# Causal mask of the second half of the key scores: a third product in PSUM in place of GpSimd's selects

## What was changed

For the second half (h = 1) GpSimd makes no selects. TensorE adds a third product to each bank, with the constant `row_mask` (a large negative number where the query comes before the key) as weights and the identity, repeated over the bank's diagonal blocks, as the moving operand: 256 columns in a bank of steps u = 0 and 1, 512 in one of step u = 2. The second context product waits for ScalarE's exponents alone. The first half stays as it was.

```diff
-        ready = sb("ready0", [P, 1 + 8])
+        ready = sb("ready0", [P, 1 + 4])
...
-                    pool.wait_ge(s["ready"], 1 + 8 * b)
+                    pool.wait_ge(s["ready"], 1 + 4 * b)
                     for q in range(KEY_PAIRS):
                         gp, u = q // 3 % 2, q % 3
-                        if u >= 1:
+                        if u >= 1 and q < HALF:
...
                     def context(h):
 
-                        pe.wait_ge(s["masked"], 1 + KEY_PAIRS * b + HALF * h + HALF)
+                        if h == 0:
+                            pe.wait_ge(s["masked"], 1 + HALF * b + HALF)
+                        else:
+                            pe.wait_ge(s["probs"], 1 + KEY_PAIRS * (b + 1))
...
                         for n, r in enumerate(rows):
                             o = RING[2 * slot + n]
                             moving = m["shift"][r, h, 2 * u:2 * u + 2, 0:T] if u < 2 else m["shift"][r, h, :, T:3 * P]
-                            ins = pe.matmul(o[:], m["ones_at"][r, :], moving, start=False, stop=True)
+                            ins = pe.matmul(o[:], m["ones_at"][r, :], moving, start=False, stop=h == 0)
+                            if h == 1:
+                                o = o[:].rearrange("p (j q) -> p j q", j=2 if u < 2 else 4)[:, :, 0:P]
+                                ins = pe.matmul(o, m["row_mask"][:], m["ident_bf"][:].unsqueeze(1).broadcast_to(
+                                    [P, o.shape[1], P]), start=False, stop=True)
                         ins.then_inc(s["key_scores"], 1)
```

## What the kernel has to compute

```python
q = _apply_rope((x @ Wq).reshape(b, t, 32, 8).transpose(0, 2, 1, 3))
k = _apply_rope((x @ Wk).reshape(b, t, 8, 8).transpose(0, 2, 1, 3))
v = (x @ Wv).reshape(b, t, 8, 8).transpose(0, 2, 1, 3)
k, v = jnp.repeat(k, 4, axis=1), jnp.repeat(v, 4, axis=1)
scores = jnp.einsum('bhqd,bhkd->bhqk', q, k)
scores = jnp.where(causal, -jnp.inf, scores)
attn = jax.nn.softmax(scores / jnp.sqrt(jnp.float32(8)), axis=-1)
ctx = jnp.einsum('bhqk,bhkd->bhqd', attn, v)
...
x = x + s * g          # s: attention, g: silu of the feed-forward; then the second layer
```

## The kernel as it stood

| what | value |
| --- | --- |
| median of 3 runs | 1124.34 us (1120.31 to 1127.26) |
| profiled execution, its time | 1126.49 us |
| profiled execution, its span | 1124.8 us |
| TensorE busy | 968.5 us (86%) |
| VectorE busy | 669.1 us (59%) |
| ScalarE busy | 428.9 us (38%) |
| GpSimd busy | 315.3 us (28%) |
| of it affine_select | 82.3 us in 96 instructions |
| chain that ended last: TensorE's share | 28% |

### One profiled run, no edit

One profiled execution on the slowest core, in us unless ns is written; L12 is line 12 of the kernel. 1 busy time (PEld: TensorE's weight loads), 2 busy tenths in 40 slices (PEclk: granted clock), 3 DMA queues, 4 the chain that ended last, 5 costly groups with the idle time before them and its releaser, 6 DMA issues. The chain is left out here.

```text
span 1124.8 us, 18443 instructions
## 1 busy us (share of the span) xinstructions
PE 968.5 (86%) x5164; PEld 606.6 (54%) x5204; DVE 669.1 (59%) x1674; ACT 428.9 (38%) x854; POOL 315.3 (28%) x559
## 2 busy tenths in 40 slices
PE   1976798898898898898898895399999999999997
PEld 0842454554554554554554552276776667677665
DVE  7486472572662572572662665376867667686772
ACT  2325235335334334335334333134443343443333
POOL 4014225125234225125234216412212211222000
PEclk9675899999999998999999996599999999999999
DMA  8621011111111110111111115101101110110000
GB/s 282 242 83 70 28 48 31 47 48 37 40 46 34 40 48 28 47 48 37 39 46 37 44 35 169 54 25 43 34 28 34 33 29 29 42 34 28 20 10 11
DMA packets 36750, 59.32 MB, mean 53 GB/s; under 512 B 7073, under 2 KB 30689, under 8 KB 36209
## 3 DMA queue, kind: packets, MB, share of 16 engines
q1 hardware_dynamic: 28224, 26.59, 7.2%
q0 software_dynamic: 6864, 18.75, 6.3%
q10 hardware_dynamic: 1632, 13.63, 3.1%
HBM read 41.45 MB, written 16.91 MB: 52 GB/s over the span
## 5 line engine op out<-in xcount | busy, mean ns | idle before, releaser
L745 PE MATMUL bank<-large,expert_work 128*128 x316 | 152.0, 604 | 6.0 <-issue 4.4
L1246 DVE TENSOR_SCALAR expert_work<-bank 128x256 f32<-128x256 f32 x79 | 33.6, 425 | 169.4 <-PE bank L745 169.4
L1201 DVE TENSOR_REDUCE nmax<-ring 128x2 f32<-128x512 f32 (+1 forms) x192 | 119.8, 683 | 2.0 <-PE ring L639 1.2
L869 ACT ACTIVATE shared<-ring 128x1024 f32<-128x1024 f32 x96 | 95.4, 1025 | 49.5 <-PE ring L697 31.6
L905 ACT ACTIVATE expert_work<-expert_work 128x256 f32<-128x256 f32 x79 | 32.9, 417 | 171.3 <-DVE expert_work L1246 171.3
L1629 PE MATMUL bank<-xnT,large 128*128 128x256 f32 (+1 forms) x384 | 92.9, 381 | 0.0
L386 POOL DMA_INDIRECT rows_in<-normed_rows,rows_no x79 | 82.9, 1049 | 15.5 <-issue 8.7
L765 PE MATMUL bank<-w,expert_work 128*128 x316 | 87.1, 400 | 0.0
L382 POOL COPY rows_no<-block_tokens 128x1 uint32 (+1 forms) x79 | 15.6, 198 | 246.4 <-PE bank L576 233.5
L466 POOL TENSOR_SCALAR_AFFINE_SELECT shared<-shared 128x512 f32<-128x512 f32 (+1 forms) x96 | 82.3, 873 | 0.0
L745 PEld LDWEIGHTS bank<-large,expert_work 128*128 128x128 f32 x316 | 58.3, 193 | 44.4 <-issue 38.9
(11 more groups left out here) (265 smaller groups left out, 2059.4 us busy)
## 6 DMA issues: line engine op xcount, KB each, us to landing
expert_rows<-expert_work SPq DMA_DIRECT2D x79, 128.0 KB, 1.8
large<-in_w ACTq DMA_DIRECT2D x2, 4096.0 KB, 18.4
w<-in_w ACTq DMA_DIRECT2D x2, 2048.0 KB, 10.8
attention_rows<-s_sb SPq DMA_DIRECT2D x9, 256.0 KB, 2.1
large<-attention_rows SPq DMA_DIRECT2D x9, 256.0 KB, 3.4
normed_rows<-w SPq DMA_DIRECT2D x8, 256.0 KB, 18.0
out_x<-dout SPq DMA_DIRECT2D x8, 256.0 KB, 2.2
shift<-nmaxT SPq DMA_DIRECT2D x96, 6.0 KB
```

The source lines that it names most:

```text
L745: ins = pe.matmul(HB[:], rowsT[:, c * P:(c + 1) * P], w1[:, c, bass.ds(e * 2 * I, 2 * I)], start=False, stop=(c == KC - 1))
L869: act.activation(dst, PAIR[slot].rearrange("p (g n) -> p g n", g=2), ACT.Exp, scale=float(HD0) ** -0.5).then_inc(s["probs"], 1)
L1201: V.tensor_reduce(dst, src, AX.X, ALU.max, negate=True).then_inc(s["row_max"], 1)
L1246: V.tensor_scalar(gate, HB[:, 0:I], LIMIT, 0.5, ALU.min, ALU.mult).then_inc(s["gate_in"], 1)
```

## Forecast, written ahead of the run

The prediction took TensorE to bound the six middle batches, with the selects on the path only in the first and last. Its terms, 12 + 5 - 5.8 - 4 = 7 us more on 1124, gave 1131 us; it predicted 1130 us, range 1117 to 1141.

## On the chip

New time over old: 1.0359, so slower.

The changed kernel takes 1161.07 us (median of 4 runs, 1155.97 to 1171.05) against 1122.32 us of the kernel before (4 runs). The ratio is 1.0359, with a 95% interval of 1.032 to 1.0399: 3.6% slower, outside the predicted range of 1117 to 1141 us. The profiled execution is the slowest of the four: 1171.05 us, span 1169.3 us; it lies 10 us above the median, and what the profile shows is the loss of that execution.

What follows compares the result with a forecast made beforehand.

Steps and rivals of the forecast that it cites:

- the stream of 2 x 256 columns: Middle batches: 256 more bf16 columns are 107 ns of stream, a batch's 4,096 new columns 1.7 us.
- the lost overlap of the two shift products: Middle batches: a mask product on all rows between two shift products breaks their overlap, about 0.1 us in each of six steps.
- The step of the prediction that failed: Middle batches: a mask product between a step's two shift products costs about 0.1 us beyond its stream, as lost overlap.
- 2.0 us were forecast: Each middle batch: 2.3 us of added cost less 0.3 us for waits, so 2.0 us, 12 us in six batches.
- waits on ScalarE: Middle batches: TensorE's waits on ScalarE swallow some of the added cost, 0.3 us a batch.
- GpSimd's selects had been off the path: Six middle batches: TensorE bounds the kernel and finds the selects long done, so taking them away buys nothing.
- 5.8 forecast: First batch: TensorE's wait of 5.78 us for the selects should come back in full.
- 4 forecast: Last batch: of TensorE's 7.53 us wait for the selects only some 4 us should come back.
- the 9.8 us of the forecast: First and last batch: waits for the selects that come back, 5.8 us and 4 us, before the new products' cost.
- 5 forecast: First and last batch: new products run 4 us in each, about 3 us hidden by other waits together, leaving 5 us.
- The way to the other side that the prediction named: Whole kernel: overlap survives, end batches' products vanish into waits, TensorE's clock stays up at 685 to 700 us; about 1116 us.

## Looking back

### Why the prediction was wrong

The main cause of the loss is the place of the mask products, not their number. The change puts a product on all 128 rows behind each bank's shift product, which works on the 32 rows of one row group, so that TensorE goes from 32 to 128 to 32 to 128 rows within a step, and the two shift products no longer run side by side. A step is the key scores of two PSUM banks; a batch has six in its second half, four with 256 new columns a bank and two with 512. With the same twelve mask products of a batch moved behind both shift products of their step, nothing else changed, the kernel took 1126.64 us in place of 1161.07, a ratio to the kernel before of 1.0047 in place of 1.0359. Seven eighths of the net loss were the order.

One step of 256 new columns a bank, at the full clock and with work on 128 rows behind it; one of the six middle batches at the full clock; and the whole kernel:

| second half's mask | step | middle batch | time, ratio to before |
| --- | --- | --- | --- |
| none | 0.66 us | 82.4 us | 1116.55 us, 0.9940 |
| behind both shift products | 0.89 us | 84.4 us | 1126.64 us, 1.0047 |
| one ahead, one behind | 1.19 us | 86.2 us | 1142.97 us, 1.0205 |
| one behind each (the change) | 1.42 us | 87.6 us | 1161.07 us, 1.0359 |

- The first line to the second, 0.23 us: the stream of 2 x 256 columns, forecast as 2 x 107 ns. That term was right.
- The second to the third, 0.30 us: two more changes of height in a step, with the shift products still side by side. The forecast had no term for this. What it looks like in the rows: two shift products side by side hold the engine for 0.23 us when more work on 32 rows follows and 0.33 us when work on 128 rows does. The Trainium skill, "TensorEngine Tiling (Array Packing)", section "Key Properties", says that changing the tiling mode, and not just the tile, drains TensorE. The trace agrees that a change costs time, 0.10 to 0.15 us each; whether a drain or an uncovered weight load makes up that time these runs don't tell apart.
- The third to the fourth, 0.23 us: the lost overlap of the two shift products. Side by side they take 0.23 us for 512 columns each, about the time of one such stream (2 x 107 ns). With a product on all rows between them each pays its own. The forecast had this term at about 0.1 us, two streams of 512 columns (0.43 us) less the 0.32 us from the pair's start to the next work; but that work was on 128 rows, and 0.1 us of the 0.32 was the change of height.

The step of the prediction that failed is the cost of a mask product on all rows between the two shift products. It was put at about 0.1 us in each of six steps, as lost overlap alone. It was 0.53 us (1.42 - 0.89), or 3.2 us in a batch (87.6 - 84.4), and more than half of it was the changes of height. A middle batch became 5.2 us longer at the full clock (87.6 against 82.4), where 2.0 us were forecast: 1.7 us of stream, 0.6 us for the overlap, and 0.3 us taken off for waits on ScalarE. Nothing was swallowed by such waits: four steps at 0.76 us and two at 0.97 us (1.63 - 0.66) already make 5.0 of the 5.2 us. The order with both masks behind has just the 2.0 us of the forecast (84.4 against 82.4), but by luck, since it does not lose the overlap that the forecast charged for.

Two other runs say that it takes a product on all rows, and not more columns or a change of type. With the mask product left in its place in the program but on the 32 rows of its own row group, same columns and same bf16 type (so only 32 of a block's 128 queries are masked), a step took 0.79 us and the kernel 1121.80 us (ratio 1.0018); the two shift products still started together there, so this run removes the changes of height and the lost overlap at once. With the product on 128 rows left in its place but cut to 128 columns a bank, a step still took 1.30 us and the kernel 1154.93 us (ratio 1.0290).

The forecast had a second omission, the clock in the middle batches. In the profiled execution of the changed kernel the six middle batches took 549.6 us, 24 us over six times 87.6; before, it was 8 us over six times 82.4. Two of them took 96.8 us at a mean granted clock of 0.89. Its timeline where the clock fell from full (2.4 GHz) to half (1.2 GHz):

```profile
453.81 0.50 PE L692 MATMUL ring<-qT,kT 32*128 32x512 f32 x2 [1.14 <-ACT shared L876]
...
455.75 0.50 PE L695 MATMUL ring<-qT,kT 32*128 32x512 f32 x2
456.09 0.52 PE L700 MATMUL ring<-shift,ones_at 32*128 32x512 f32 x1
456.54 0.61 PE L703 MATMUL ring<-ident_bf,row_mask 128*128 128x512 bf16 x1
457.08 0.79 PE L700 MATMUL ring<-shift,ones_at 32*128 32x512 f32 x1
457.80 0.61 PE L703 MATMUL ring<-ident_bf,row_mask 128*128 128x512 bf16 x1
```

It fell amid the steps in question, and a step that takes 1.5 us at the full clock (368.21 to 369.71 us) then took 2.5 us (461.11 to 463.63 us). A lower clock is not new in itself. The rows below give a window, its length, the busy time of PE, PEld, DVE, ACT and POOL, and then TensorE's granted clock (0.53, 0.57, 0.51). The first row, from the kernel before, is a dip of 7 us in a middle batch, 39 us behind the batch's start; it is there without any mask too. The second row is the same dip in the changed kernel. The third is the one of the timeline above, 13.7 us long (456.2 to 469.9 us), and only it has no counterpart before the change:

```profile
335.00:342.30 7.30, 6.97 (x17) 3.15 (x18) 0.00 (x0) 3.56 (x6) 5.15 (x11) 0.53 0.14 44
435.00:443.00 8.00, 7.85 (x20) 3.53 (x22) 0.10 (x1) 3.88 (x7) 5.27 (x11) 0.57 0.15 49
456.00:470.00 14.00, 14.00 (x34) 6.37 (x33) 1.11 (x4) 4.45 (x7) 1.55 (x3) 0.51 0.06 19
```

Both batches of 96.8 us have the long dip, and in both it begins in the step after the one that waited 1.14 us for ScalarE. The same holds for two batches of the kernel with 128 columns a bank, which has the same order (94.2 us at a clock of 0.91, against 86.6 us at the full clock). No other profiled execution has it: with the masks behind both shift products the six middle batches took 83.7 to 84.6 us, all at the full clock, and with one ahead and one behind they had a clock of 0.97 or more. The mean clocks of all executions point the same way: 0.951 to 0.962 in ten with the masks behind both, 0.932 to 0.947 in the four of the changed kernel. That the broken stream brings the clock down is argued from this, not shown by a run that changes the clock alone. The share also varies: of the four executions one took 1171.05 us at a mean clock of 0.932 and one 1155.97 us at 0.947, and the profiled one is the first.

What was right: in the middle batches GpSimd's selects had been off the path and taking them away gave nothing (82.4 us at the full clock, without any mask and before). In the first and the last batch they had been on it. Without selects and without products the first stage was 7.6 us shorter (123.7 against 131.3 us; 5.8 forecast) and the last batch 2.2 us (76.9 against 79.1 us; 4 forecast, since the context's copy stands behind ScalarE's tanh and the tanh behind VectorE's sum over gathered rows). That the two come to the 9.8 us of the forecast is luck, as one was too small and the other too large. With the products the two were 2.7 and 1.2 us shorter, 3.9 us together, where the forecast's terms make 4.8 (5.8 + 4 - 5); the products cost 5.9 us there (9.8 - 3.9) against 5 forecast. The way to the other side that the prediction named, an end below the kernel before with the overlap kept and a clock that stays up in the last batch, did not come: the overlap was lost, the last batch's mean clock was 0.85 against 0.84, and in the middle batches the clock went down. The sum by the measured terms of the profiled execution: 31.2 us for the steps at the full clock, 16.0 us for more time at the low clock, -3.9 us in the end batches and 1.2 us in the rest make 44.5 us, the difference of the spans. The medians differ by 38.8 us.

### What to carry to other kernels

Price a product that is put into a stream of products on row groups by what stands on either side of it, not by its columns: here one step cost 0.23 us more or 0.76 us more for the same columns. Put products of the same height together, and keep those of different row groups side by side. Before taking the distance between two starts as the cost of the first, look at whether the work behind it has the same height; and when work moves from an engine with idle time to the one that bounds, look first for the stretch where it was waited for, here two batches of eight.

### What was not expected of the hardware

- In this kernel a change between work on 32 and on 128 rows costs 0.10 us where a pair of shift products is followed by one or the other (0.23 and 0.33 us), and two more of them in a step cost 0.30 us.
- Two fp32r products (float32r in the kernel, f32 in the rows) of 512 columns on different row groups take 0.23 us together. Two bf16 products of 256 columns on 32 rows of different row groups, behind such a pair, added 0.13 us to a step (0.79 against 0.66 us) where on 128 rows they added 0.23 us (0.89).
- TensorE's granted clock fell to half for 13.7 us behind a stretch in which its rows follow one another, with one wait of 1.14 us for ScalarE. The kernel with both masks behind has the same wait of 1.14 us in its steps and kept the full clock in all its middle batches. Dips of 3 to 7 us are in other kernels too, the one before included; the long ones in the middle batches were seen only in the two kernels that have the mask product of each bank right behind its shift product.
